# An earlier branch between two programs, a second buffer for squares, other units for the operand builds, and a new order at the end, in an 8-core layer kernel

## The chip, the cores and the metric

The kernel runs on all 8 cores of one Trainium2 chip, as one program that branches on the core's number. No core talks to another. The metric is the time on the device in microseconds of the slowest core; lower is better. Cores 0 to 3 are on one die, 4 to 7 on the other. Engines: PE is TensorE, ACT is ScalarE, DVE is VectorE, POOL is GpSimd, SP is SyncE, which only issues DMAs here.

## What is computed

One layer: a gated linear recurrence with its projections, a residual and a layer norm, then a quantized feed-forward part with a residual and a layer norm. x has 4 sequences of 2048 tokens and 2048 features; the weights of the first part are 2048 x 2048, those of the second 8192 x 2048 in 8-bit integers.

```
xn = rmsnorm(x) * rms_w
f  = sigmoid(xn Wf + bf);  z = (xn Wz) * sigmoid(xn Wzg)
h_t = f_t * h_(t-1) + z_t                       # along the sequence
y  = ((silu(xn Wga) * (xn Wgb)) * h) Wout + b   # then  y + x
x  = layernorm(x + y + x)
g, u = x Wg, x Wu          # weights (q - 128) * scale
x  = layernorm(x + (silu(g) * u) Wd)
```

## The kernel before

**Two roles.** A pair of cores shares a sequence. The even core (first role, "a") owns its first 1120 tokens, the odd core (second role, "b", `R.second`) the last 928. The recurrence runs along the tokens, so the odd core first computes f, zg and z of the first 1120 tokens for itself, scans them (L1282) and keeps only the last column as `carry`.

**Units.** The work on TensorE is a row of units, each one block of 256 output features against all tokens of the core. A unit (`product`, L707 to L740) is a Strassen step: seven products M5, M2, M3, M4, M1, M6, M7, each 16 matmuls (8 on an odd core's own tokens), M5 in one pair of PSUM banks, M2 in a second, M1 in the third, the other products added to them. VectorE makes five sums of weight blocks for the unit after (`weight_sums`, L1105) and ScalarE and VectorE take the results out: copies `t5`, `t2` (ACT L1052, L1054), their sum (DVE L1373), two outputs after M3 and M4 (ACT `c_out` or DVE), L1426 after M1, and two outputs after M6 and M7 (DVE L1458 and L1477; L1433 and L1436 in the last kind of unit). Before its M5 a unit waits for L1426 of the one before.

**Order.** Every engine has its list of instructions, written out in Python loops over the units `u`; semaphores tie them. The first 6 units (`tensor_first`, `scalar_first`, `vector_first`, some 100 us) use the first 1120 tokens on both roles and are the same code. Then each of the three engines branches on the core's number into `tensor_program`, `scalar_program`, `vector_program` of its role (L1589 to L1611). GpSimd and SyncE do the same after their own first parts. Units come as f, zg, z (a scan follows each z), then ga, gb per block; an odd core has 27 units of f, zg, z before its own; unit u has z where u mod 3 is 2. Then come 8 units "o" (output projection), and four times 8 gate and up units and 8 "d" units (down projection), whose partial sums `yb` go to memory and come back, except in the last 8 units "d".

**Own tokens of an odd core.** Between units 6 and 13 (`STAT_OWN0`) `own_stats` sums the squares of its own x: GpSimd loads a pair of blocks `xq` (L495), ScalarE squares each block into `sqo` (L1023), and TensorE adds it up with two groups of four small matmuls (L644). After that VectorE makes the root's inverse and TensorE spreads it. In units 18 to 25 (`BUILD0` + k) VectorE builds the operands of its own tokens, `scale_pair` (L1247 to L1256) and `combine` (L1241 to L1245): nine instructions per k, at the end of a unit's work, so after the scan where the unit has one. A load `xq` number k of this second round waits for build k-2.

**The end.** In a unit "d" with p >= 24 VectorE multiplies the four blocks of `yb` by a scale and adds the residual `xres` (L1450), four instructions after L1436. GpSimd adds t5 into both blocks of `ev` (L566, L567) before L1433 and L1436. `xres` is loaded by SyncE (L453), two buffers, and `yb` by GpSimd, when `s_yf` says that a buffer was used up. Then ScalarE squares the results (L970), TensorE sums them (L759) and, after a few small steps, transposes the results in 9 tiles (8 on odd cores; L785), ScalarE and VectorE scale them (L1089, L1570), and SyncE stores each half of a tile (L460).

Of the kernel before, what the change touches and what calls it, by code (L numbers as in the profile page):

```python
# [8 lines left out]
BF16 = mybir.dt.bfloat16  # L9
U8 = mybir.dt.uint8  # L10
AF = mybir.ActivationFunctionType
ALU = mybir.AluOpType
# [165 lines left out]
def build_program():  # L178
# [27 lines left out]
    def at(offset, name, shape, dt):  # L206
        return nc.alloc_sbuf_tensor_at(name, shape, dt, offset=offset)
# [15 lines left out]
    o_og = take(4 * TMAX)  # L223
# [70 lines left out]
    s_stat = sem("s_stat")  # L294
# [30 lines left out]
    for R in roles:  # L325

        o_xo, o_go = (o_rb, o_ra) if R.second else (o_ra, o_rb)
        R.o_xo, R.o_go = o_xo, o_go
        if R.second:
            R.xo_pre = first  # L330
        R.xo = at(o_xo, "xo_b", [128, 7, 8, R.H], BF16) if R.second else first
        R.go = at(o_go, "go_" + R.name, [128, 7, 8, R.H], BF16)
        R.yln = at(o_xo + 3 * 16 * R.H, "yln_" + R.name, [128, KD, R.T], BF16)
        R.fo = at(o_go, "fo_" + R.name, [128, 7, 8, R.H], BF16)
        R.ho = at(o_xo, "ho_" + R.name, [128, 7, 8, R.H], BF16)
        R.yfin = at(o_go, "yfin_" + R.name, [128, KD, R.T], BF16)
        o_late = o_go + 2 * KD * TMAX
        R.sq2 = [at(o_late + 2 * TMAX * j, f"sqf{j}_" + R.name, [128, R.T], BF16) for j in range(2)]
        R.xres = [at(o_late + 4 * TMAX + 8 * HMAX * j, f"xres{j}_" + R.name, [128, 4, HMAX], BF16)
                  for j in range(2)]  # L340
        R.tiles = R.tail_tiles()
        places = [o_xo + 8192 * j for j in range(7)] + [o_raw[0], o_raw[1]]
        R.to = [at(places[j], f"to{j}_" + R.name, [128, D], F32) for j in range(len(R.tiles))]
        if R.second:
            o_tail = o_rb + 7 * 16 * R.H
            R.xq = [at(o_tail + 4 * R.T * j, f"xq{j}", [128, 2, R.T], BF16) for j in range(2)]
            R.sqo = at(o_tail + 8 * R.T, "sqo", [128, R.T], BF16)
            R.st_own = [at(o_bt, "sto0", [128, R.n], F32), at(o_bt + 4 * R.n, "sto1", [128, R.n], F32),
                        at(o_tail + 10 * R.T, "sto2", [128, R.n], F32)]
            assert o_tail + 10 * R.T + 4 * R.n <= o_rb + REGION  # L350
            R.rb_own = at(o_og, "rb_own", [128, R.T], F32)

    def half(view, h, H):
        return view[:, h * H:(h + 1) * H]


    STAT_OWN0, STAT_FIN, STAT_SEL, BUILD0 = 6, 15, 16, 18
    L_STAT0, L_BUILD0 = 3, 15

    def operand(R, u, pos):  # L360
# [20 lines left out]

    def sel_base(R):

        return 8 + (12 if R.second else 0)

    def bc_counts(R):
        first = 4
# [34 lines left out]
    with nc.Block() as block:  # L422
# [218 lines left out]
        def tensor_program(t, R):  # L641
# [157 lines left out]
            def own_stats(u):  # L799

                if not R.second:
                    return
                k = u - STAT_OWN0
                if 0 <= k < 8:
                    for j in range(2):
                        t.wait_ge(s_sq, 32 + 2 * k + j + 1)
                        ins = stat_group(7, R.sqo[:], R.n, k == 0 and j == 0, k == 7 and j == 1)
                        if j == 0:
                            ins.then_inc(s_sel, 1)
                    ins.then_inc(s_stat, 1)  # L810
                if u == STAT_SEL:
                    t.wait_ge(s_fin, fin_counts(R)[1])
                    for c in range(4):
                        select(t, R.st_own[2][:], 6 + c // 2, R.n, c, (c % 2) * R.n)
# [88 lines left out]
        def scalar_program(a, R):  # L903
# [108 lines left out]
            def own_stats(u):  # L1012
                if not R.second:
                    return
                if STAT_OWN0 <= u < STAT_OWN0 + 8:
                    k = u - STAT_OWN0
                    a.wait_ge(s_xp[k % 2], 16 * (k // 2 + 1))
                    for j in range(2):
                        if j == 1:
                            a.wait_ge(s_sel, 8 + k + 1)  # L1020
                        elif k >= 1:
                            a.wait_ge(s_stat, 32 + k)
                        a.activation(R.sqo[:], R.xq[k % 2][:, j, :], AF.Square).then_inc(s_sq, 1)  # L1023
                if u == STAT_FIN:
                    a.wait_ge(s_fin, fin_counts(R)[0] + 1)
                    a.activation(R.st_own[1][:], R.st_own[0][:], AF.Sqrt).then_inc(s_sqrt, 1)
                if u == STAT_SEL + 1:
                    for c in range(2):
                        a.wait_ge(s_sel, 8 + 8 + 2 * c + 2)
                        a.activation(R.rb_own[:, 2 * c * R.n:(2 * c + 2) * R.n], ps[:, 6 + c, 0:2 * R.n], AF.Copy).then_inc(s_bc, 1)  # L1030

            for u in range(N_FIRST_UNITS, R.N):
# [171 lines left out]
        def vector_program(v, R):  # L1204
# [157 lines left out]
            def unit(u):  # L1362
# [53 lines left out]
                elif kind == "d" and p >= 8:  # L1416
# [4 lines left out]
                    v.wait_ge(s_mm, R.mm[u] + 4)  # L1421
                    v.tensor_tensor(cut(u, yb[slot][:, 2, 0:H]), psv(u, y), cut(u, yb[slot][:, 2, 0:H]), ALU.add).then_inc(s_c, 1)

                v.wait_ge(s_mm, R.mm[u] + 5)
                v.wait_ge(s_d, R.two[u] + 1)
                v.tensor_tensor(cut(u, tu), psv(u, z), cut(u, tu), ALU.subtract).then_inc(s_d, 1)  # L1426
# [2 lines left out]
                if kind == "d":  # L1429
                    slot = p % 2  # L1430
                    if p >= 8:
                        v.wait_ge(s_dp, 2 * (p - 8) + 1)
                        v.tensor_tensor(cut(u, yb[slot][:, 3, 0:H]), psv(u, x), cut(u, ev0), ALU.add).then_inc(s_e, 1)  # L1433
                        v.wait_ge(s_dp, 2 * (p - 8) + 2)
                        v.wait_ge(s_mm, R.mm[u] + 7)
                        v.tensor_tensor(cut(u, yb[slot][:, 0, 0:H]), psv(u, y), cut(u, ev1), ALU.add).then_inc(s_e, 1)  # L1436
                    else:
                        if p >= 2:
                            v.wait_ge(s_ys[slot], 16 * (p // 2))
                        v.tensor_tensor(cut(u, yb[slot][:, 3, 0:H]), psv(u, x), cut(u, tu), ALU.add).then_inc(s_e, 1)  # L1440
                        v.wait_ge(s_mm, R.mm[u] + 7)
                        v.tensor_tensor(cut(u, yb[slot][:, 0, 0:H]), psv(u, y), cut(u, tu), ALU.add).then_inc(s_e, 1)
                    if p >= 24:
                        q = p - 24
                        v.wait_ge(s_xll[q % 2], 16 * (q // 2 + 1))
                        v.wait_ge(s_e, R.two[u] + 2)
                        v.wait_ge(s_c, R.two[u] + 2)
                        for j, row, h in ((1, 0, 1), (2, 1, 0), (3, 1, 1), (0, 0, 0)):
                            i = q + 8 * row
                            v.scalar_tensor_tensor(half(R.yfin[:, i], h, H), yb[slot][:, j, 0:H], dsc[:, i:i + 1],  # L1450
                                                   R.xres[q % 2][:, j, 0:H], ALU.mult, ALU.add).then_inc(s_yf, 1)
                    return
# [72 lines left out]
            for u in range(N_FIRST_UNITS, R.N):  # L1525
                if u == R.u_ffn:
                    norm_finish(2)
                    v.wait_ge(s_bc, bc_counts(R)[2])
                unit(u)
                if R.second and u == STAT_FIN - 1:  # L1530
                    v.wait_ge(s_stat, stat_counts(R)[1])
                    rms_finish(v, ps[:, 7, 0:R.n], R.st_own, R.n, fin_counts(R)[0], sqrt_counts(R)[1])
                if R.second and 0 <= u - BUILD0 < 8:
                    k = u - BUILD0
                    if k == 0:
                        v.wait_ge(s_bc, bc_counts(R)[1])
                    v.wait_ge(s_xp[k % 2], 16 * (4 + k // 2 + 1))
                    scale_pair(R.xo, k, R.H, R.xq[k % 2][:, 0], R.xq[k % 2][:, 1], R.rb_own, xo_base(R)[0], 0)
# [49 lines left out]

        @block.tensor  # L1589
        def _(t):  # L1590
            tensor_first(t)
            with t.If((t.partition_id() & 1) == 0):
                tensor_program(t, roles[0])
            with t.Else():
                tensor_program(t, roles[1])

        @block.scalar
        def _(a):
            scalar_first(a)
            with a.If((a.partition_id() & 1) == 0):  # L1600
                scalar_program(a, roles[0])
            with a.Else():
                scalar_program(a, roles[1])

        @block.vector
        def _(v):
            vector_first(v)
            with v.If((v.partition_id() & 1) == 0):
                vector_program(v, roles[0])
            with v.Else():  # L1610
                vector_program(v, roles[1])  # L1611

    es.close()
# [93 lines left out]
```

## Time and profile before

The time is 2098.49 us, the median of 3 runs (2095.85 to 2098.9). The profiled execution took 2112.55 us, its slowest core (core 6) has a span of 2110.8 us from its first to its last instruction.

| engine, core 6 | busy us | share |
|---|---|---|
| PE | 2026.7 | 96% |
| PE weight load | 1633.7 | 77% |
| DVE | 1309.8 | 62% |
| ACT | 828.0 | 39% |
| POOL | 133.4 | 6% |

In rows of a timeline: start us, busy us, engine, line, operation, output<-inputs, shapes, count, and in square brackets the engine's idle time before it and what ended that. In rows of a wait: us in total, times, longest.

### The profile page before, as it was taken

Reading aid. Unit: us, or ns where it says so; the run is one execution under the profiler, and the core shown is the slowest. Engines: PE = TensorE matmul, PEld = TensorE weight load, DVE = VectorE, ACT = ScalarE, POOL = GpSimd, SP = SyncE. Lnnn points to the kernel's source line nnn. Section 1 sums busy time; section 2 is a strip of 40 time slices with the busy share of each in tenths; the row PEclk is TensorE's granted clock in tenths of the full one; section 3 lists DMA queues with packets and bytes.
Section 4 is the critical chain, followed back from the end, with each engine's and each line's share of the span. In section 5 each row is a group of like instructions: output and inputs, shape, how many; then the busy total and the mean of one; then the engine's idle time right before and its main releaser. Section 6 shows DMA issues by size and latency. Waiting matters only on the chain.

```text
span 2110.8 us, 42486 instructions; the slowest of 8 cores (2087.9 to 2110.8 us)
## 1 busy us (share of the span) xinstructions
PE 2026.7 (96%) x16844; PEld 1633.7 (77%) x16844; DVE 1309.8 (62%) x2054; ACT 828.0 (39%) x757; POOL 133.4 (6%) x176
## 2 busy tenths in 40 slices
PE   5899999999999979999999999999999999999994
PEld 3577888888877757888888888888888888888883
DVE  3765666666666586666446666556666555666773
ACT  4221222222223345444444444334444334444442
POOL 1000000000000000000000000220000220000220
PEclk9778999999999979999999999999999999999996
DMA  9333444444446314011341111552111552110435
GB/s 153 62 57 64 81 81 79 83 78 78 79 90 106 76 46 158 31 43 39 128 169 43 41 41 41 197 205 69 41 41 41 189 189 93 41 41 24 168 110 176
DMA packets 38089, 188.56 MB, mean 89 GB/s; under 512 B 5312, under 2 KB 5312, under 8 KB 25600
## 3 DMA queue, kind: packets, MB, share of 16 engines
q0 software_dynamic: 18368, 119.15, 23.7%
q1 hardware_dynamic: 19520, 66.60, 9.6%
q8 instruction: 142, 2.33, 0.5%
q14 instruction: 59, 0.48, 0.1%
HBM read 203.96 MB, written 41.29 MB: 116 GB/s over the span
## 4 chain that ended last, share of the span: by engine, by line
PE 91%; DVE 4%; DMA 2%; issue 1%; ACT 1%; POOL 0%; DVEq 0%; ACTq 0%; POOLq 0%
PE ps L737 86%; PE ps L685 2%; PE ps L599 2%; DMA xs<-x_first 1%; DMA raw<-wo 1%; DVE to_a L1570 0%; DVE wsum L1105 0%; DVE yln_a L1304 0%; DVE tt L1300 0%; DVE tt L1301 0%; DVE xo_first L1169 0%; DVE xo_first L1173 0%; PE ps L759 0%; PE ps L644 0%; PE ps L572 0%
## 5 line engine op out<-in xcount | busy, mean ns | idle before, releaser
L737 PE MATMUL ps<-fo_a,wsum 128*128 128x280 bf16 x4800 | 582.5, 283 | 1.8 <-DVE ho_a L1273 1.8
L737 PEld LDWEIGHTS ps<-fo_a,wsum 128*128 128x128 bf16 x4800 | 469.6, 98 | 104.4 <-issue 2.1
L933 ACT ACTIVATE raw<-wu,off 128x4096 bf16<-128x4096 uint8 x100 | 370.3, 3704 | 171.5 <-PE ps L737 157.8
L1105 DVE TENSOR_TENSOR wsum<-raw 128x1024 bf16<-128x1024 bf16 x685 | 423.0, 682 | 19.8 <-ACT raw L933 11.4
L737 PE MATMUL ps<-xo_first,wsum 128*128 128x280 bf16 x2960 | 374.8, 290 | 5.2 <-DVE og L1391 4.2
L737 PEld LDWEIGHTS ps<-xo_first,wsum 128*128 128x128 bf16 x2960 | 296.6, 100 | 77.5 <-issue 5.8
L737 PE MATMUL ps<-ho_a,wsum 128*128 128x280 bf16 x2560 | 311.0, 283 | 0.0
L737 PEld LDWEIGHTS ps<-ho_a,wsum 128*128 128x128 bf16 x2560 | 249.9, 98 | 55.4 <-issue 1.1
L1052 ACT ACTIVATE t<-ps 128x560 f32<-128x560 f32 x137 | 87.3, 637 | 462.9 <-PE ps L737 462.8
L1426 DVE TENSOR_TENSOR t<-ps,t 128x560 f32<-128x560 f32 x137 | 101.6, 742 | 245.1 <-PE ps L737 244.3
L737 PE MATMUL ps<-fo_a,raw 128*128 128x280 bf16 x1920 | 238.6, 283 | 0.0
L737 PEld LDWEIGHTS ps<-fo_a,raw 128*128 128x128 bf16 x1920 | 187.9, 98 | 40.9
L737 PE MATMUL ps<-xo_first,raw 128*128 128x280 bf16 x1184 | 156.1, 292 | 8.1 <-DVE xo_first L1173 7.1
L1458 DVE TENSOR_TENSOR ev<-ps,t 128x560 f32<-128x560 f32 x105 | 77.9, 742 | 130.6 <-PE ps L737 130.5
L1054 ACT ACTIVATE t<-ps 128x560 f32<-128x560 f32 x137 | 87.3, 637 | 166.4 <-PE ps L737 166.4
L737 PEld LDWEIGHTS ps<-xo_first,raw 128*128 128x128 bf16 x1184 | 118.2, 100 | 40.0 <-issue 11.5
L1373 DVE TENSOR_TENSOR t<-t,t 128x560 f32<-128x560 f32 x137 | 101.1, 738 | 64.5 <-ACT t L1054 64.3
L737 PE MATMUL ps<-ho_a,raw 128*128 128x280 bf16 x1024 | 127.3, 283 | 0.0
L737 PEld LDWEIGHTS ps<-ho_a,raw 128*128 128x128 bf16 x1024 | 100.2, 98 | 21.8
L1477 DVE TENSOR_TENSOR ev<-ps,t 128x560 f32<-128x560 f32 x105 | 77.8, 741 | 57.0 <-PE ps L737 53.0
L566 POOL TENSOR_TENSOR ev<-t,yb 128x560 f32<-128x560 f32 x24 | 32.7, 1362 | 752.7 <-DVE t L1426 752.7
L737 PE MATMUL ps<-go_a,wsum 128*128 128x280 bf16 x640 | 77.8, 283 | 0.0
(184 smaller groups left out, 1462.7 us busy)
## 6 DMA issues: line engine op xcount, KB each, us to landing
y_acc<-yb POOLq DMA_DIRECT2D x24, 1120.0 KB, 4.4
yb<-y_acc POOLq DMA_DIRECT2D x24, 1120.0 KB, 6.0
wu<-wg SPq DMA_DIRECT2D x34, 512.0 KB, 3.6
wu<-wu SPq DMA_DIRECT2D x34, 512.0 KB, 3.4
wu<-wdn SPq DMA_DIRECT2D x32, 512.0 KB, 3.3
raw<-wf POOLq DMA_DIRECT2D x8, 1024.0 KB, 8.1
raw<-wzg POOLq DMA_DIRECT2D x8, 1024.0 KB, 8.8
raw<-wz POOLq DMA_DIRECT2D x8, 1024.0 KB, 8.9
```

The lines of the kernel that those rows point to most:

```text
L566: g.tensor_tensor(ev[:, 0, 0:R.H], t5[:, R.so[u] % 2, 0:R.H], yb[slot][:, 3, 0:R.H], ALU.add).then_inc(s_dp, 1)
L599: return t.matmul(ps[:, R.bank(u, q), 0:NMAX], raw[R.raw_slot(u)][:, 2 * r + c, k, :], xs[:, R.block[u], k, c, h, :], start=(k == 0 and c ...
L685: return t.matmul(ps[:, R.bank(u, q), 0:w], raw[slot][:, 2 * r + c, k, :], quarter_operand(R, u, c, h, k), start=(k == 0 and c == 0), stop ...
L737: ins = t.matmul(ps[:, 2 * slot + b, 0:w], lhs, op[:, k, b * w:(b + 1) * w], start=(pos in (M5, M2, M1) and k == 0), stop=(k == 7), skip_g ...
L933: a.activation(raw[i % 2][:].rearrange("p a b c -> p (a b c)"), wu8[i % 2][:].rearrange("p a b c -> p (a b c)"), AF.Identity, bias=off[:, ...
L1052: a.activation(cut(u, t5[:, R.so[u] % 2, 0:H]), psv(u, x), AF.Copy).then_inc(s_t, 1)
L1054: a.activation(cut(u, t2[:, R.so[u] % 2, 0:H]), psv(u, y), AF.Copy).then_inc(s_t, 1)
L1105: v.tensor_tensor(W[:, i], A[:, one], A[:, two], op).then_inc(s_ws, 1)
L1373: v.tensor_tensor(tu, tu, t2[:, R.so[u] % 2, 0:H], ALU.add).then_inc(s_d, 1)
L1426: v.tensor_tensor(cut(u, tu), psv(u, z), cut(u, tu), ALU.subtract).then_inc(s_d, 1)
L1458: v.tensor_tensor(cut(u, ev0), psv(u, x), cut(u, tu), ALU.add).then_inc(s_e, 1)
L1477: v.tensor_tensor(cut(u, ev1), psv(u, y), cut(u, tu), ALU.add).then_inc(s_e, 1)
```

## The change

1. The three computing engines branch before their first part, and each side of the branch has its own copy of it.
2. `sqo` becomes two buffers; the second lies where `og` is later. ScalarE squares both blocks one behind the other, TensorE no longer signals after the first group, and the counts of `s_sel` are adapted.
3. The builds of own operands go to units given by a table: 0 and 1 in unit 18, 2 in 19, 3 and 4 in 21, 5 in 22, 6 in 24, 7 in 25.
4. In the last eight units "d" the two result instructions that need blocks 1 and 2 of `yb` come before L1426 (with the wait for `xres`), those that need 3 and 0 stay behind L1436.

```diff
-            R.sqo = at(o_tail + 8 * R.T, "sqo", [128, R.T], BF16)
+            R.sqo = [at(o_tail + 8 * R.T, "sqo0", [128, R.T], BF16), at(o_og, "sqo1", [128, R.T], BF16)]
...
-    STAT_OWN0, STAT_FIN, STAT_SEL, BUILD0 = 6, 15, 16, 18
+    STAT_OWN0, STAT_FIN, STAT_SEL = 6, 15, 16
+    BUILD_AT = {18: (0, 1), 19: (2,), 21: (3, 4), 22: (5,), 24: (6,), 25: (7,)}
...
-        return 8 + (12 if R.second else 0)
+        return 8 + (4 if R.second else 0)
...
-                        ins = stat_group(7, R.sqo[:], R.n, k == 0 and j == 0, k == 7 and j == 1)
-                        if j == 0:
-                            ins.then_inc(s_sel, 1)
+                        ins = stat_group(7, R.sqo[j][:], R.n, k == 0 and j == 0, k == 7 and j == 1)
...
+                    if k >= 1:
+                        a.wait_ge(s_stat, 32 + k)
                     for j in range(2):
-                        if j == 1:
-                            a.wait_ge(s_sel, 8 + k + 1)
-                        elif k >= 1:
-                            a.wait_ge(s_stat, 32 + k)
-                        a.activation(R.sqo[:], R.xq[k % 2][:, j, :], AF.Square).then_inc(s_sq, 1)
+                        a.activation(R.sqo[j][:], R.xq[k % 2][:, j, :], AF.Square).then_inc(s_sq, 1)
...
+                if kind == "d" and p >= 24:
+                    q = p - 24
+                    v.wait_ge(s_xll[q % 2], 16 * (q // 2 + 1))
+                    v.wait_ge(s_c, R.two[u] + 2)
+                    for j, row, h in ((1, 0, 1), (2, 1, 0)):
+                        i = q + 8 * row
+                        v.scalar_tensor_tensor(half(R.yfin[:, i], h, H), yb[p % 2][:, j, 0:H], dsc[:, i:i + 1],
+                                               R.xres[q % 2][:, j, 0:H], ALU.mult, ALU.add).then_inc(s_yf, 1)
                 v.wait_ge(s_mm, R.mm[u] + 5)
                 v.wait_ge(s_d, R.two[u] + 1)
                 v.tensor_tensor(cut(u, tu), psv(u, z), cut(u, tu), ALU.subtract).then_inc(s_d, 1)
...
                         q = p - 24
-                        v.wait_ge(s_xll[q % 2], 16 * (q // 2 + 1))
-                        v.wait_ge(s_e, R.two[u] + 2)
-                        v.wait_ge(s_c, R.two[u] + 2)
-                        for j, row, h in ((1, 0, 1), (2, 1, 0), (3, 1, 1), (0, 0, 0)):
+                        for j, row, h in ((3, 1, 1), (0, 0, 0)):
+                            v.wait_ge(s_e, R.two[u] + (1 if j else 2))
...
-                if R.second and 0 <= u - BUILD0 < 8:
-                    k = u - BUILD0
+                for k in BUILD_AT.get(u, ()) if R.second else ():
...
         def _(t):
-            tensor_first(t)
             with t.If((t.partition_id() & 1) == 0):
+                tensor_first(t)
                 tensor_program(t, roles[0])
             with t.Else():
+                tensor_first(t)
                 tensor_program(t, roles[1])
```

The branches of ScalarE and VectorE change in the same way.

## Rows read from the trace of the kernel before

**Rows 1.** Spans of all cores: us from first to last instruction, mean granted clock.

```profile
core 0: 2091.3 us, clock 0.979
core 1: 2092.6 us, clock 0.976
core 2: 2087.9 us, clock 0.978
core 3: 2097.2 us, clock 0.973
core 4: 2093.0 us, clock 0.979
core 5: 2093.7 us, clock 0.976
core 6: 2110.8 us, clock 0.966
core 7: 2107.6 us, clock 0.967
```

**Rows 2.** Waits of PE, core 1.

```profile
PE ps L644 <- ACT sqo L1023: 9.9, 8, 1.2
```

**Rows 3.** Timeline around the old branch: core 1 (first row), core 4 (two rows).

```profile
104.16 4.88 DVE L1282 TENSOR_TENSOR_SCAN hscan<-fgate,zval 128x1120 bf16<-128x1120 bf16 x2 [3.57 <-issue]
...
103.92 4.88 DVE L1282 TENSOR_TENSOR_SCAN hscan<-fgate,zval 128x1120 bf16<-128x1120 bf16 x2 [1.06 <-issue]
...
113.55 3.97 PE L737 MATMUL ps<-xo_first,wsum 128*128 128x280 bf16 x32 [0.80 <-DVE t L1426]
```

**Rows 4.** Timeline of core 1 around the build in unit 20.

```profile
334.42 0.70 DVE L1250 SCALAR_TENSOR_TENSOR xo_b<-xq,rw,rb_own 128x464 bf16<-128x464 bf16 x1
...
338.31 0.40 DVE L1245 TENSOR_TENSOR xo_b<-bt,xo_b 128x464 bf16<-128x464 bf16 x1
...
338.62 3.10 DVE L1105 TENSOR_TENSOR wsum<-raw 128x1024 bf16<-128x1024 bf16 x5
...
343.47 5.56 PE L737 MATMUL ps<-xo_first,wsum 128*128 128x280 bf16 x32 [2.75 <-DVE t L1426]
```

**Rows 5.** Timeline of core 6: unit "d" 24 (first row) and the last unit.

```profile
1958.52 0.73 DVE L1422 TENSOR_TENSOR yb<-ps,yb 128x560 f32<-128x560 f32 x1
...
2059.77 0.74 DVE L1426 TENSOR_TENSOR t<-ps,t 128x560 f32<-128x560 f32 x1 [2.10 <-PE ps L737]
...
2064.57 2.94 DVE L1450 SCALAR_TENSOR_TENSOR yfin_a<-yb,dsc,xres_a 128x560 bf16<-128x560 f32 x4 [0.17 <-DVE yb L1436]
```

**Rows 6.** Timeline of core 6 at the start: VectorE's first instructions.

```profile
12.84 3.22 DVE L1130 TENSOR_SCALAR raw<-raw,rw 128x256 bf16<-128x256 bf16 x16 [12.84 <-DMA sel<-sel_f]
```

**Rows 7.** Timeline of core 1 in the last unit.

```profile
2055.42 2.54 DVE L1450 SCALAR_TENSOR_TENSOR yfin_b<-yb,dsc,xres_b 128x464 bf16<-128x464 f32 x4 [0.17 <-DVE yb L1436]
```

**Rows 8.** Loads of xres by SyncE, core 6: durations, first and last issue, landing.

```profile
L453 SPq DMA_DIRECT2D xres_a<-x_ln x7: 326/326/424, 1950.7 to 2024.9; - x7
...
DMA to landing us min/median/max: 3.6/3.8/6.5
```

**Rows 9.** Windows while stores run, core 4, then core 0; last: DMA share, GB/s.

```profile
core 4: us, PE busy (x) PEld busy (x) DVE busy (x) ACT busy (x) POOL busy (x), PEclk, DMA share, GB/s
2060.00:2069.00 9.00, 7.60 (x104) 6.73 (x101) 7.66 (x6) 7.05 (x6) 0.00 (x0) 0.87 1.02 402
2069.00:2087.00 18.00, 0.02 (x1) 0.00 (x0) 1.47 (x2) 1.27 (x2) 0.00 (x0) 0.60 1.02 287
...
2069.00:2084.00 15.00, 0.00 (x0) 0.00 (x0) 0.00 (x0) 0.00 (x0) 0.00 (x0) 0.56 1.02 316
```

**Rows 10.** Timeline: issue of the output's store, core 4, then core 5.

```profile
2058.70 19.14 SPq L460 DMA_DIRECT2D out<-to_a  x18
...
2067.11 13.61 SPq L460 DMA_DIRECT2D out<-to_b  x16
```

**Rows 11.** DMA issues of core 6: count, KB each, median us to landing.

```profile
xs<-x_first POOLq DMA_DIRECT2D x16, 280.0 KB, 31.6
```

More of the change, by code:

```diff
@@ L1028, in own_stats @@
                     for c in range(2):
-                        a.wait_ge(s_sel, 8 + 8 + 2 * c + 2)
+                        a.wait_ge(s_sel, 8 + 2 * c + 2)
                         a.activation(R.rb_own[:, 2 * c * R.n:(2 * c + 2) * R.n], ps[:, 6 + c, 0:2 * R.n], AF.Copy).then_inc(s_bc, 1)
@@ L1598, in _ @@
         def _(a):
-            scalar_first(a)
             with a.If((a.partition_id() & 1) == 0):
+                scalar_first(a)
                 scalar_program(a, roles[0])
             with a.Else():
+                scalar_first(a)
                 scalar_program(a, roles[1])
@@ L1606, in _ @@
         def _(v):
-            vector_first(v)
             with v.If((v.partition_id() & 1) == 0):
+                vector_first(v)
                 vector_program(v, roles[0])
             with v.Else():
+                vector_first(v)
                 vector_program(v, roles[1])
```

## The prediction, made before the changed kernel was run

> **What bounds the kernel now.** I read the spans of the eight cores first. The time is that of the slowest core, and the cores run two programs: even cores (0, 2, 4, 6) own 1120 tokens, odd cores own 928 and also compute the first 1120 tokens' scan inputs. In the profiled execution cores 6 and 7 ended last, at 2110.8 and 2107.6, with a granted clock of 0.966 and 0.967 against 0.973 to 0.979 elsewhere. Of the six undisturbed cores the even ones ended at 2087.9 to 2093.0 and the odd ones at 2092.6 to 2097.2 [rows 1]. The reported time of that execution is 2112.55, so 1.75 lies outside the span of 2110.8. Core 3 with it makes 2097.2 + 1.75 = 2098.95, and the median of the runs is 2098.49. I take it that the runs looked like this execution without the disturbance of cores 6 and 7, and that an **odd** core set the time. What the change takes from the odd cores therefore counts only down to the even cores; below that only what the even cores lose counts. So each part is costed for both kinds of core.
>
> TensorE is busy nearly throughout on either kind, so an edit pays only where TensorE stands still: the waits of PE give these places, the timelines around them what is queued in front, and at the end the windows over the output's store.
>
> **Squares of own tokens (odd cores only).** Each of eight units has two groups of small statistics matmuls; the second waits for ScalarE's second square, because there is one buffer. PE waited 9.9 us for it, in 8 pieces of 1.2 [rows 2]. With two buffers both squares run one behind the other, right after the copies of products M3 and M4, and PE still has M1, M6 and M7 ahead of it (48 matmuls, some 5.8 us at full clock by 3.97 for 32 [rows 3]). Two squares of about 1 us lie beside them. ScalarE also comes earlier to the last two outputs of the unit. Odd: **-9.9**. Even: 0.
>
> **Own operands in units without scans (odd only).** One build is nine VectorE instructions, from 334.42 to 338.71, so 4.3 us; it stood between the scan of unit 20 and the five weight sums (3.1 us) that unit 22 needs, and PE then stood 2.75 us. The 32 matmuls behind the stall took 5.56 us, partly at the lower clock level (1.2 GHz), where they take 3.97 at 2.4 GHz [rows 3, 4]. This occurs twice (units 20 and 23), and 4.3 us less on VectorE exceeds the 2.75 in both: -5.5 for the stalls, -3.1 for the clock after them. In return units 18 and 21 hold two builds, 8.6 us, plus 3.1 of weight sums and four 0.74 us combinations: 14.7 against 13.3 us for 112 matmuls (3.97 x 3.5) [rows 3 to 5]. At most 1.4 us each can surface; part of the unit before is still to be used up and units 19 and 22 are 3 us below full, so I take 0.4 each, +0.8. Each build also releases a load on GpSimd's queue: load k waits for build k-2, and the weights of unit k+19 are queued behind it. In the new order build k-2 is still nearly a unit ahead of build k, whose data waits for it, and the weights queued behind are those of a unit three ahead, so none is late. Odd: **-7.8** (-5.7 to -8.6).
>
> **The early branch.** Before the scan VectorE stands 3.57 us on an odd core (branch taken) and 1.06 on an even one (not taken) [rows 3]. On odd cores PE waits for that scan through a ScalarE output: **-3.4** (its full 3.57 to 2.5). On even cores the scan has cover: PE stood 0.80 us on core 4 for VectorE's L1426, the third thing behind the scan [rows 3]; core 2 showed less than half of it, cores 0 and 6 nothing. Even: **-0.8** on core 4, 0 to 0.8 elsewhere. The branch now stands at the start, where VectorE is idle for 12.84 us until its first constants and weights land [rows 6]; ScalarE and TensorE start computing later still. I cost it at nothing there. Without that cover it would cost the same 1.06 or 3.57.
> The Trainium skill ("Runtime: NRT & Kernel Launch", Instruction fetch mechanics) says that a taken branch out of the prefetched window forces a DMA fetch of the target before execution goes on. That speaks against this move, since the fetch now falls among the bulk loads; what it would do is a rival below.
>
> **Finished blocks' results first (both).** In unit 31 VectorE ends with L1436, then after 0.17 us runs four L1450 instructions in 2.94 us, and the square, the statistics and the whole tail hang on the last [rows 5]. Two of the four need only blocks that were finished at L1422. They move ahead of L1426, where VectorE stands 2.10 us for PE; they need 0.17 + 1.47 = 1.64 of it. Hidden with 0.46 to spare on even cores. Behind L1436 remain two, and the first of them needs no fresh write, so the 0.17 goes too. Even: **-1.64** (-1.2 if the gap comes back, and -1.2 too if the cover is short by 0.4). Odd: four take 2.54 [rows 7], so 1.27 + 0.17 = **-1.44**. In units 24 to 30 the same pair delays L1426 and all that waits for it (GpSimd's L566 and L567, L1433, the next unit's M5) by at most its own 1.64 us; PE has M6 and M7 (3.9 us) before M5 asks, so nothing. The wait for the residual moves forward as well: in unit 24 its transfer is issued at 1950.7 and took at most 6.5 us, so it is there at 1957.2, and L1422 started at 1958.52 [rows 5, 8]. One us of cover; the worst landing is the one I used.
>
> **What is late next: the output's store.** Each core ends with a store that runs long after its last arithmetic: 1120 x 2048 x 4 bytes = 9.18 MB on an even core. Alone it runs at 402 GB/s (22.8 us); from 2069 to 2087, when its partner core 5 stored too, core 4 got 287; core 0 got 316 from 2069 to 2084 beside core 1 [rows 9]. Core 4's store began at 2058.70, core 5's at 2067.11 [rows 10]. Core 4 lost 18 x 115/402 = 5.1 us to this. After the change core 5 is some 22.5 us earlier (9.9 + 7.8 + 3.4 + 1.4), its store begins at 2044.6 and core 4's at 2056.3. By then 4.7 of core 5's 7.6 MB are out; the other 2.9 MB at 287 GB/s are 10 us of overlap, which cost core 4 2.9 us. Gain **-2.2** on core 4 (0 if the overlap stays as long as it was, -5.1 if none is left). Core 0 in the same way: 15 x 86/402 = 3.2 us lost before, about 1.4 after. Core 2 was nearly free of overlap because core 3 was late, and loses some 2 us now.
> The Trainium skill ("HBM Reference", Specifications (TRN2)) says that the two cores of a pair share a memory's bandwidth: about 425 GB/s alone and 358 each when both stream. The trace has 402 alone, but 287 and 316 in the overlap [rows 9]. By the page's two figures core 4 would gain about 1 us here in place of 2.2, and the time would be 2091.
>
> **Sum.** Odd: 9.9 + 7.8 + 3.4 + 1.4 = 22.5 less, 2097.2 becomes 2074.7: out of the race. Even: core 4, 2093.0 - 1.64 - 0.80 - 2.2 = 2088.4; core 0, 2091.3 - 1.64 - 1.8 = 2087.9; core 2, about the same. With 1.75 outside the span: **2090 us**, 8.4 below the median. The disturbed execution itself would go from 2110.8 to about 2106 by the same terms.
>
> **The rivals.**
> A. The even cores were as late as the odd ones in the runs. Rows 1 show core 6 above core 7, and pairs differ by up to 9 us, so the assumption of the first paragraph may fail in part. Then only an even core's terms count, and without overlap gain that is 1.6 to 4.6: 2094 to 2097. Chance 0.22.
> B. No overlap is left at the store, as the odd cores gain more or the even ones start later: a further 2.9, 2085 to 2087. Chance 0.06.
> C. The branch's fetch at the start is stuck behind the first loads, as a fetch from memory shares the DMA engines with them. The x_first transfers took a median of 31.6 us from issue to landing [rows 11]; a fetch that waited as long would end 31.6 - 12.84 = 18.8 us beyond the cover. On odd cores alone this eats 18.8 of 22.5 and the time is 2095; on even cores too it gives 2090 + 18.8 = 2109, **slower** than before. It decides from a fetch of about 12.8 + 8.4 = 21 us. Against it: constants issued in the same microseconds are in by 12.84, and straight code is fetched through the same stretch now. Chance 0.03 for each kind.
> D. The clock of cores 6 and 7 [rows 1] comes into the measured runs, for instance because odd TensorEs pause less: core 6 was 17.8 above core 4, so 2106 to 2108. Core 7, with its pauses, had the same clock as core 6 without them, which speaks against a link. Chance 0.04.
> E. The change doesn't do what it says (new stalls in the double units or a late buffer keep odd cores above 2090): 2090 to 2098. Chance 0.05.
>
> **How the numbers follow.** The forecast has 0.57, its own range 2087.5 to 2093. The range 2086 to 2096.5 takes in A to its upper part and half of B, and leaves out some 0.18. Faster by over 0.2% (about what a measurement of this kernel can tell from no change, 4.2 us, so below 2094.3): the forecast, B, a fifth of A, half of E and of C's odd case, 0.71. Slower by over 0.2%: 0.07. Within: 0.22.
>
> **What would show it.** Right: the spans have every odd core 15 us or more below its even partner; no PE wait for L1023; no 2.75 us stall of PE behind L1426 near 343 and 388; VectorE's pause before the first scan gone; two L1450-type instructions between L1422 and L1426, two behind L1436 and the square 1.6 us sooner after it; even stores at 402 GB/s for most of their length. Wrong: an even core as late as 2095 at full clock, a first VectorE instruction later than 12.84, or a pause over 2.1 us that ends after L1426's place in unit 31.

## The result and the profile after

The changed kernel takes **2090.72 us** (median of 11 runs); the kernel before beside it took 2098.07 (11 runs). The ratio is 0.9967, with a 95% interval of 0.9958 to 0.9975: 0.33% faster, some 7 us. The forecast was 2090.0. The profiled execution took 2090.87, its slowest span is 2089.1, so 1.77 lies outside. (Some executions have cores that ran at a lower clock than usual, such as cores 6 and 7 of [rows 1]: the medians below include them, the means of spans leave out such cores, and counts of executions leave out those with such a core.)

The spans of all cores, answering to [rows 1]:

```profile
core 0: 2087.3 us, clock 0.980
core 1: 2067.6 us, clock 0.981
core 2: 2089.1 us, clock 0.978
core 3: 2066.4 us, clock 0.979
core 4: 2087.3 us, clock 0.979
core 5: 2066.0 us, clock 0.982
core 6: 2088.7 us, clock 0.979
core 7: 2069.0 us, clock 0.979
```

Every odd core is 20 to 23 us below its even partner. The waits of PE on core 1, longest first, answer to [rows 2]:

```profile
PE ps L600 <- DVE raw L1127: 16.4, 1, 16.4
PE ps L738 <- DVE xo_first L1170: 9.4, 8, 1.6
PE ps L738 <- DVE t L1431: 7.2, 4, 5.2
PE ps L738 <- DVE og L1388: 5.2, 1, 5.2
```

None is for a square of own tokens. In the timeline of PE, core 1, the two groups of four small matmuls, one for each buffer, now run one behind the other without idle time (one row, x8, and the row behind it). The other rows are the places of the builds and answer to [rows 4]:

```profile
114.52 0.38 PE L645 MATMUL ps<-sqo,ones 128*32 128x232 bf16 x8
114.83 3.99 PE L738 MATMUL ps<-xo_first,wsum 128*128 128x280 bf16 x32
...
301.59 3.97 PE L738 MATMUL ps<-xo_first,wsum 128*128 128x280 bf16 x32 [0.66 <-DVE t L1431]
311.63 7.79 PE L738 MATMUL ps<-xo_first,wsum 128*128 128x280 bf16 x64 [0.34 <-DVE zval L1378]
342.95 3.97 PE L738 MATMUL ps<-xo_first,wsum 128*128 128x280 bf16 x32 [0.65 <-DVE t L1431]
```

Both stalls of 2.75 us are gone. What is left stands in the units with two builds, and behind it 32 matmuls take 3.97 us, so the clock stayed at 2.4 GHz. VectorE's first scan on core 1 (answers to [rows 3]), and ScalarE's first instructions there:

```profile
104.42 4.87 DVE L1279 TENSOR_TENSOR_SCAN hscan<-fgate,zval 128x1120 bf16<-128x1120 bf16 x2
```

```profile
10.32 1.28 ACT L884 ACT_TABLE_LOAD   x1 [10.32 <-issue]
11.62 0.20 ACT L884 ACTIVATE warm<-ones 128x1 f32<-128x1 bf16 x1
```

The pause before the scan has gone, and ScalarE of the odd cores now starts late. One sign that the prediction named for being wrong did appear: VectorE's first instruction is at 13.96 to 14.88 us on the eight cores, later than the 12.84 of [rows 6]. It was a poor sign, since 12.84 was core 6 alone; in the profiles of kernels with the old branch the first instruction is at 12.79 to 14.70.

The old branch also stopped TensorE itself, and the prediction did not see that. PE of core 1 between its first part and the scan, in the kernel before:

```profile
92.21 6.58 PE L737 MATMUL ps<-xo_first,wsum 128*128 128x280 bf16 x32 [10.87 <-DVE xo_first L1171]
...
110.00 6.22 PE L737 MATMUL ps<-xo_first,wsum 128*128 128x280 bf16 x32 [5.06 <-ACT fgate L999]
```

In the changed kernel these matmuls begin at 85.10 us, right behind the last ones of the first part, and the second wait is gone as well:

```profile
104.64 4.22 PE L738 MATMUL ps<-xo_first,raw 128*128 128x280 bf16 x18 [1.04 <-DVE xo_first L1170]
108.71 5.88 PE L738 MATMUL ps<-xo_first,wsum 128*128 128x280 bf16 x48
```

The last unit of core 6, VectorE, answers to [rows 5]:

```profile
2037.63 1.51 DVE L1427 SCALAR_TENSOR_TENSOR yfin_a<-yb,dsc,xres_a 128x560 bf16<-128x560 f32 x2
2039.63 0.74 DVE L1431 TENSOR_TENSOR t<-ps,t 128x560 f32<-128x560 f32 x1 [0.49 <-PE ps L738]
...
2043.53 0.74 DVE L1441 TENSOR_TENSOR yb<-ps,ev 128x560 f32<-128x560 f32 x1 [0.67 <-POOL ev L568]
2044.18 1.51 DVE L1453 SCALAR_TENSOR_TENSOR yfin_a<-yb,dsc,xres_a 128x560 bf16<-128x560 f32 x2
```

Two results stand in the gap and 0.49 of it is left. The windows over the store of core 4 (last two columns: DMA share, GB/s) answer to [rows 9]:

```profile
2060.00:2066.00 6.00, 4.71 (x74) 4.14 (x74) 5.75 (x5) 5.28 (x5) 0.00 (x0) 1.00 1.03 359
2066.00:2072.00 6.00, 1.63 (x27) 1.31 (x24) 3.38 (x3) 3.04 (x3) 0.00 (x0) 0.94 1.03 411
2072.00:2078.00 6.00, 0.00 (x0) 0.00 (x0) 0.00 (x0) 0.00 (x0) 0.00 (x0) 0.50 1.02 406
```

From 2066 on, when core 5 is through (its span is 2066.0), core 4 moves 406 to 411 GB/s. (That the spans of two cores start at the same moment is taken for granted here, as in the prediction; that the rate rises just where the partner's span ends speaks for it.) The issues of the store on core 5, then on core 4 (of [rows 10]):

```profile
2043.34 17.27 SPq L461 DMA_DIRECT2D out<-to_b  x16
...
2058.78 21.08 SPq L461 DMA_DIRECT2D out<-to_a  x18
```

### The profile page after: what moved, and what is told of

It is laid out like the page before. It is cut to its first block, busy times and chain, and to the rows that moved or that the text cites. A ratio compares the mean times of both kernels' runs of the same rounds, so it can differ in the third digit from the quotient of the medians.

```text
span 2089.1 us, 42494 instructions; the slowest of 8 cores (2066.0 to 2089.1 us)
## 1 busy us (share of the span) xinstructions
PE 2002.5 (96%) x16844; PEld 1622.1 (78%) x16844; DVE 1309.8 (63%) x2054; ACT 828.0 (40%) x757; POOL 133.4 (6%) x176
## 4 chain that ended last, share of the span: by engine, by line
PE 91%; DVE 4%; DMA 2%; issue 1%; ACT 1%; POOL 0%; DVEq 0%; ACTq 0%; POOLq 0%
PE ps L738 86%; PE ps L686 2%; PE ps L600 2%; DMA xs<-x_first 1%; DMA raw<-wo 1%; DVE to_a L1572 0%; DVE wsum L1102 0%; PE ps L573 0%; DVE xo_first L1170 0%; DVE yln_a L1301 0%; DVE tt L1297 0%; DVE tt L1298 0%; DVE xo_first L1166 0%; PE ps L760 0%; PE ps L645 0%
## 5 line engine op out<-in xcount | busy, mean ns | idle before, releaser
L738 PE MATMUL ps<-xo_first,wsum 128*128 128x280 bf16 x2960 | 361.7, 284 | 6.3 <-DVE og L1388 4.5
L738 PEld LDWEIGHTS ps<-xo_first,wsum 128*128 128x128 bf16 x2960 | 290.2, 98 | 71.6 <-issue 7.3
L738 PE MATMUL ps<-xo_first,raw 128*128 128x280 bf16 x1184 | 151.3, 286 | 9.3 <-DVE xo_first L1170 9.3
```

What stands on the lines that cost most here:

```text
L738: ins = t.matmul(ps[:, 2 * slot + b, 0:w], lhs, op[:, k, b * w:(b + 1) * w], start=(pos in (M5, M2, M1) and k == 0), stop=(k == 7), skip_g ...
```

## The experiments

In each, the kernel before ran beside the other kernels on the same chip, and spans are means over cores and executions, with a standard error of 0.3 to 0.5 us. A difference of two such means has some 0.5. The even and odd cores of the kernel before are at 2090.5 and 2092.5 in the first set of runs (the next four kernels), 2091.3 and 2093.0 in the second, 2090.6 and 2093.0 in the third (e_odd, e_latebranch).

**Which cores set the time before: c_before**, the kernel before without an edit.

> The kernel before once more, for the spans of all eight cores in every one of its runs. My theory (the odd cores set the time of the kernel before): in most runs the slowest core is an odd one, some 2094 to 2098, and the slowest even one 2 to 5 us below it. Rival (the even cores were as late as the odd ones): the slowest even core is within 1 us of the slowest odd one on the mean, and the gain of the change comes from the even cores alone.

Median 2097.07, ratio 0.998 [0.9937, 1.0023]; even 2091.2, odd 2093.0. Over the 33 executions of the kernel before that count in the three sets, the slowest core is an odd one in 31. The assumption of the prediction's first paragraph holds, but the distance is small: the latest odd core is at 2094.9 on the mean, the latest even one at 2092.9.

**Squares alone: e_squares.**

```diff
-            R.sqo = at(o_tail + 8 * R.T, "sqo", [128, R.T], BF16)
+            R.sqo = [at(o_tail + 8 * R.T, "sqo0", [128, R.T], BF16), at(o_og, "sqo1", [128, R.T], BF16)]
...
```

> Only the two buffers for the squares of own tokens. Theory: on odd cores PE's wait for the second square (9.9 us) is gone, and their spans are 9.9 us shorter than in the kernel before, less what the stores then share; even spans are unchanged but for the store's overlap (0 to -2). The time is then set by the even cores: -3 to -5 us. Rival (nothing else frees the odd cores: VectorE becomes late behind the scans, as every unit is 1.2 us shorter): odd spans less than 6 us shorter.

Odd cores 2081.9 (10.6 less), even 2091.1 (no change). Only two executions count (2095.4 and 2093.8), so there is no ratio; the spans carry the verdict, those of the odd cores with a standard error of 0.9.

**Builds alone: e_builds.**

```diff
-    STAT_OWN0, STAT_FIN, STAT_SEL, BUILD0 = 6, 15, 16, 18
+    STAT_OWN0, STAT_FIN, STAT_SEL = 6, 15, 16
+    BUILD_AT = {18: (0, 1), 19: (2,), 21: (3, 4), 22: (5,), 24: (6,), 25: (7,)}
...
```

> Only the new table of builds. Theory: both stalls of 2.75 us behind L1426 are gone with the slow matmuls after them, and units 18 and 21 give back 0.4 us each: odd spans 7.8 us shorter (5.7 to 8.6). In the profile of the whole change the units with two builds gave back 0.66 + 0.34 and 0.65 + 0.26 us, so by that 7.0 is likelier. Even spans unchanged but for the store. Rival (the stalls only move to other units): less than 4.

Median 2096.35, ratio 0.9959 [0.9913, 1.0004]; odd 2087.5, 5.0 less, where more was expected; even 2090.7.

**Branch alone: e_branch.**

```diff
-            tensor_first(t)
             with t.If((t.partition_id() & 1) == 0):
+                tensor_first(t)
                 tensor_program(t, roles[0])
...
```

> Only the branch ahead of the first part. Theory: odd spans 3.4 us shorter, even spans 0 to 0.8 shorter, the first VectorE instruction as before (12.8 to 14.5), since the later start of ScalarE on odd cores (10 us in the profile of the whole change, 2.7 before) lies under the first loads. Rival (the fetch at the start costs part of it): first matmuls at 16 us or later where they were at 15.4, and odd spans less than 2.5 shorter, even spans up to 1 us longer.

Median 2113.46, ratio 1.0016 [0.9969, 1.0063], which decides nothing. The spans do: odd 2088.7, 3.8 less; even 2089.1, 1.3 less. Rival C, a fetch that outlasts the cover, is out. TensorE's stop behind the first part (10.87 us on core 1 before) is gone here too, on all eight cores, though only the branch was moved.

**Tail alone: e_tail.**

```diff
+                if kind == "d" and p >= 24:
+                    ...
+                    for j, row, h in ((1, 0, 1), (2, 1, 0)):
...
-                        for j, row, h in ((1, 0, 1), (2, 1, 0), (3, 1, 1), (0, 0, 0)):
+                        for j, row, h in ((3, 1, 1), (0, 0, 0)):
...
```

> Only the new order of the four result instructions in the last eight units. Theory: even spans 1.64 us shorter, odd ones 1.44, the pause of VectorE before L1426's place in the last unit shrinks from 2.10 to about 0.5 and nothing else moves. Rival (the tail is bound by the store, which starts earlier but ends no sooner, since the partner core's store starts earlier too): under 0.5 us of it arrives at the end.

Median 2096.09, ratio 0.9995 [0.9969, 1.0021]: alone it is within the noise, since odd cores set the time. Even 2089.1, 2.2 less; odd 2092.3, 0.7 less.

**The cost of the partner's store: e_before_nostore and e_nostore.** The first is the kernel before, the second the changed one, both with this edit on the odd cores:

```diff
+                    if R.second and (j or lo):
+                        continue
...
```

> The kernel before, but odd cores leave out their store of the output except the first half tile, so only the even cores' stores run at the end. Theory (the partner's store takes bandwidth from the even core's): even spans 3 us shorter on the mean (by the windows 3.2 on core 0, 0.7 on core 2, 5.1 on core 4, 3.1 on core 6), their store at 402 GB/s throughout. Rival (the even store is bound by its own queue and issues): even spans within 0.5 of the kernel before. Odd spans are shorter by most of the length of their store and say nothing.

> The changed kernel, with the odd cores' store left out in the same way. It measures what overlap is left after the change. My prediction had 2.9 us of loss left on core 4 and 1.4 on core 0. The windows of the changed kernel's profile, 291 to 365 GB/s for two slices of 3 us on core 0, read like 1.1 us on the mean, so even spans 1.1 us shorter than in the changed kernel. Rival as before: 0.

The first: median 2092.35, ratio 0.9973 [0.9961, 0.9985], even 2088.0, **3.3 less**. The second: median 2088.1, ratio to the kernel before 0.9961 [0.9946, 0.9977], which does not tell it from the changed kernel's 0.9967; even 2083.9. The windows of core 4 in the second (columns as above):

```profile
2060.00:2066.00 6.00, 4.21 (x64) 3.64 (x64) 5.87 (x5) 5.51 (x5) 0.00 (x0) 1.00 1.02 398
2066.00:2072.00 6.00, 0.00 (x0) 0.00 (x0) 0.65 (x1) 0.50 (x1) 0.00 (x0) 0.73 1.03 399
2072.00:2078.00 6.00, 0.00 (x0) 0.00 (x0) 0.00 (x0) 0.00 (x0) 0.00 (x0) 0.50 1.03 396
```

Without a partner the rate stays at 396 to 399 GB/s. That the partner's store slows the even core is shown by taking it away.

**Odd edits alone: e_odd**, squares and builds, no instruction of an even core changed.

> The kernel before with the two odd-core edits alone, the second buffer of squares and the double builds; branch and tail as before, and no instruction of an even core changed. Odd cores: from 2092.5 to 2076.9 if the edits add up as measured singly (10.6 and 5.0), to 2074.8 if as predicted (9.9 and 7.8). Even cores: if the odd core's stores slow those of its neighbour, they end sooner though nothing of theirs is changed, by 1 to 3 us (2090.8 to about 2088.6; the predicted gain was 2.2 on core 4), and the time is about 2092.5. Rival: the neighbour's stores cost the even cores nothing until they are gone altogether; then the even cores stay at 2090.8 and the time is 2094.5.

Median 2113.29, ratio 0.9974 [0.9924, 1.0025]; the three executions that count took 2094.1 to 2094.3. Odd 2074.5, 18.5 less. Even 2090.2, only 0.4 less, within the error: **the number is the rival's**. Its reason is not, as the partner's store does cost the even cores something in this kernel. The windows of core 4 show it:

```profile
2060.00:2066.00 6.00, 4.18 (x64) 3.57 (x64) 5.88 (x5) 5.51 (x5) 0.00 (x0) 1.00 1.05 308
2066.00:2072.00 6.00, 0.00 (x0) 0.00 (x0) 0.53 (x1) 0.38 (x1) 0.00 (x0) 0.72 1.03 321
2072.00:2078.00 6.00, 0.00 (x0) 0.00 (x0) 0.00 (x0) 0.00 (x0) 0.00 (x0) 0.50 1.02 373
```

The stores still meet, only earlier: the slow windows have moved from the even store's end [rows 9] to its beginning. How much of the two stores overlaps is worked out further below.

**All but the branch: e_latebranch**, the changed kernel with the branch behind the first part again (e_branch's diff reversed).

> The changed kernel with the branch put back to where it stood, after the first 16 units; squares, builds and tail as changed. If the branch's price is what the single edit showed (odd cores 3.8 us sooner, even cores 1.3), the odd cores' mean span goes from 2068.7 to about 2072.5 and the even cores' from 2087.2 to about 2088.2, and since the even cores end last, the time is about 2091.2 (before 2098). The stop of 3.57 us at the scan of an odd core is back. A second question is the start: with the early branch the first VectorE instruction of every core was at 13.96 to 14.88 us and ScalarE of the odd cores began at about 10 us; if that is the branch's doing, they go back to 12.8 to 14.5 us and to 2.8 us here. Rival: the early branch only moved its cost to the start; then the odd cores end at 2068.7 here too, and the time is 2090.4.

Median 2092.31, ratio 0.9958 [0.9908, 1.0008]. Odd 2072.7, even 2087.8. Beside the changed kernel's means over its 11 runs (even 2087.2, odd 2068.7, another set of runs) the branch is worth 4.0 on odd cores and 0.6 on even ones, the latter hardly more than the error. ScalarE of the odd cores starts at 2.73 to 2.88 us again. The pause before the scan on core 5 is back, and so is TensorE's stop behind the first part (9.0 to 13.0 us on the odd cores, 2.7 to 3.6 on the even ones):

```profile
108.15 4.88 DVE L1279 TENSOR_TENSOR_SCAN hscan<-fgate,zval 128x1120 bf16<-128x1120 bf16 x2 [3.50 <-issue]
```

**A try at more: e_split1112.** Odd cores now have 18 us to spare, so 8 tokens of each even core go to its partner. (The buffers keep their old lengths, and some begin at other places than before; cut here.)

```diff
-T0, T1 = 1120, 928
+T0, T1 = 1112, 936
...
```

> The changed kernel with 1112 instead of 1120 tokens on even cores and 936 instead of 928 on odd ones. By the theory the even cores now set the time with 18 us of room on the odd ones. A unit of 13.45 us for 1120 tokens is 0.012 us per token, and an even core has 150 of its units on its own tokens: 8 tokens less are 14 us less, 2073 for the even spans. Odd cores gain 8 tokens in some 144 units and lose 8 in 27: +11, 2080. Time about 2082 to 2083. Rival (row lengths of 278 and 556 break a fast form of VectorE or a DMA's size, so that its instructions take longer): VectorE's L1105 place is unchanged, but others get over 5% longer and the time stays above 2088.

Median 2110.9, ratio **1.0067 [1.0047, 1.0087]**: slower, with even cores at 2105.9 and odd ones at 2095.8. Neither theory covers it. VectorE's forms kept their price: a combination took 736 ns in place of 742. The largest group of matmuls on core 4, changed kernel (first) and e_split1112:

```profile
L738 PE MATMUL ps<-fo_a,wsum 128*128 128x280 bf16 x4800 | 582.5, 283 | 1.8 <-DVE ho_a L1270 1.8
```

```profile
L739 PE MATMUL ps<-fo_a,wsum 128*128 128x278 bf16 x4800 | 587.3, 282 | 1.8 <-DVE ho_a L1271 1.8
```

As many matmuls with two columns fewer are busy 4.8 us longer: 122.4 in place of 121.4 ns each, though they should be 0.8 ns shorter, as 464 columns against 280 (195.9 and 119.2 ns from start to start) make 0.42 ns a column. From start to start the 280-column matmuls stand 119.1 to 119.2 ns apart throughout; at 278 one in four takes 117.4 and three take 121 to 122. An odd core's matmuls went from 195.9 (464 columns) to 196.7 for one half of the columns and over 200 for the other. On an even core that is 1.0 ns for each of 16,240 large matmuls, 16 of the 18.7 us. One thing fits: 280 and 464 bf16 columns are 560 and 928 bytes, whole multiples of 16, and 278 and 468 (556 and 936) are not, so pieces begin at other offsets. That was argued, not tried; the buffers' other places are a rival, and no other split was run.

## Why the prediction held, and where it didn't

The trace gives each stage by itself: the start of the 1st large matmul, the stretches from there to the start of the 505th, of the 1345th (the squares lie in this one), the 1905th, the 2577th (the builds) and to the end of the last, and the tail from there to the end of the span, us, mean over the cores of one profile.

```
odd cores      first  to 505  squares  to 1905  builds    rest   tail
c_before        15.7   104.5    113.0     76.0    89.1  1655.9   38.2
e_squares       15.5   103.2    103.0     75.4    88.2  1657.4   39.6
e_builds        15.9   105.2    113.0     76.3    82.6  1656.2   40.2
e_branch        16.0    99.7    113.1     75.7    88.9  1656.1   40.0
e_odd           15.5   103.6    103.0     75.2    82.6  1657.9   38.2
after           16.1    98.2    103.0     76.3    82.6  1656.1   34.9

even cores     end of last large product   tail
c_before                          2042.1   48.4
e_tail                            2042.3   45.6
e_before_nostore                  2043.0   44.9
e_odd                             2041.4   48.5
e_latebranch                      2042.5   45.0
after                             2044.5   43.6
e_nostore                         2041.3   42.9
```

**What sets the time: right.** The odd cores did before in 31 of 33 executions, the even cores do after in all nine. But core 4's 2093.0 of [rows 1] was taken as its usual span; the mean of even cores is 2090.5 to 2091.3, the latest of the four 2092.9. So the start of the even sum was a latest core, not a mean one. That it fitted was luck in part: the time asks for the latest core, and core 4 happened to stand where the latest one does on the mean: 2092.9 before and 2088.6 after, 4.3 less against the forecast's 4.6.

**Squares: right.** Forecast 9.9; the stage went from 113.0 to 103.0. Alone the edit gave 10.6 in the span, with an error of 0.9.

**Builds: right in the mechanism, 1.3 too much.** Forecast 7.8 with bounds 5.7 to 8.6; the stage went from 89.1 to 82.6, 6.5. The term mis-sized is the give-back of the double units: 0.4 each was taken, and the rows show 0.66 + 0.34 = 1.0 in the first and nearly the same in the second, so 1.9 in place of 0.8; the slack of units 19 and 22 does not help VectorE, which is behind at the end of the double unit itself. Alone in the kernel the edit gave 5.0 in the span, as the odd core's tail is 2.0 longer there (40.2 against 38.2): its store then lay beside its partner's for longer (26.9 us against 22.8, table below). That link is read from single profiles, not tried by itself.

**Branch: right in sum, with two terms left out.** Forecast 3.4 odd, 0 to 0.8 even; measured 3.8 and 4.0 odd, 0.6 (in the full change) and 1.3 (alone) even, each with an error of 0.5. The place of VectorE's stop and its 3.57 us were right.

What the text did not have is TensorE's own stop at its own branch. Over the eight profiles with the old branch PE stands 6.6 to 13.0 us on odd cores (mean 10.8) and 0.9 to 6.7 on even ones (3.9) between the first part and the next products, and 0.0 in the four with the early branch. It stood among the waits of the kernel before, put down to L1171 of VectorE, and the prediction passed over it. It cost little by itself, because VectorE is busy with the operands that PE needs next up to 103 us with either place of the branch. But it was followed by the wait of 5.06 us for the scan, and the 32 matmuls behind that took 6.22 us on core 1, at a granted clock of 0.61, in place of 3.97. That is 2.2 us for the clock (2.0 on the mean over the odd cores of the eight profiles, 0 to 2.9), a term that the prediction counted for the builds and not here. So the stretch up to the 505th matmul is 4.8 shorter in e_branch (104.5 to 99.7), not 3.4.

The start was costed at nothing. ScalarE of the odd cores begins at 9.3 to 11.7 us in place of 2.8, and the first matmul of all cores stands at 16.1 us on average over the four profiles with the early branch, against 15.65 over the eight without: **0.45 us**. At the last matmul of the first part 0.3 us of that is left, with an error of 0.2, so nothing is near enough. The 12.84 us of cover did its work with 1 to 3.5 us to spare on ScalarE; a fetch of 10 us was nearer to rival C's point of decision than the text gave it credit for. On these traces a taken branch costs VectorE 3.5 us in mid-kernel [rows 3], TensorE 10.8 there, and ScalarE 7.6 at the start, beneath the first loads. The Trainium skill ("Runtime: NRT & Kernel Launch", Instruction fetch mechanics) says that a taken branch out of the prefetched window forces a DMA fetch before execution goes on. The rows agree in that the side that takes the branch stands longer (3.57 against 1.06, 10.8 against 3.9); they show the stop and not the fetch.

**Tail edit: right.** From L1441's start to the square's start is 2.25 us on core 6 where it was 3.94, so 1.69 against 1.64 forecast. Between the two kernels without the partner's store the even tail is 2.0 shorter (44.9 to 42.9), and the same edit alone took 2.2 off the even span, some of it by less overlap (table below).

**Store overlap: the mechanism was right, its size was not.** Forecast: the loss shrinks with the overlap, 5.1 to 2.9 on core 4, 3.2 to 1.4 on core 0, and core 2 loses some 2 us. What an even core loses to its partner is its tail less the tail without a partner's store, 44.9, or 42.9 with the tail edit. The overlap is the time in which both stores run, from the later first issue to the earlier end of a span. Means over the pairs of one profile, us:

```
              overlap   loss of the even core
e_builds         26.9    5.0
e_branch         25.8    4.5
e_squares        24.2    4.5
c_before         22.8    3.5
e_tail           19.7    2.7
e_odd            18.9    3.6
e_latebranch     18.1    2.1
after             8.9    0.7
```

The loss goes with the overlap. Over 34 pairs of cores (these and the three of [rows 1] at the usual clock) the line through the points rises by 0.26 us per us and meets zero at 8 us, with a scatter of about 1 us. (A slowed store ends later and so overlaps longer; with fixed lengths for both stores the slope is 0.30 and the zero at 7.) In the changed kernel cores 0, 2 and 4 have 6.6 to 9.6 us of overlap and lose -0.4 to 0.4, while core 6 has 12.1 and loses 2.5.

This also explains e_odd. There the odd cores were 18.5 us earlier, but the overlap went only from 22.8 to 18.9: before, the odd store lay over the second half of the even one, and in e_odd it lies over its beginning. On core 4 the overlap is 19.3 us in e_odd (core 5 issues at 2050.41 and ends at 2075.2, core 4 issues at 2055.87) and 7.2 in the changed kernel (core 5 ends at 2066.0, core 4 issues at 2058.78). So the first 18.5 us that the odd core came forward took 4 us off the overlap, and the last 6, with the even cores' tail edit, took 9.

The terms that were mis-sized are the two ends of that subtraction: on core 4, 10 us of overlap and 2.9 of loss were left by the forecast, and 7.2 and none by the trace; core 2 lost 0.4 in place of 2. On the mean the gain is 2.8 us (3.5 to 0.7), where the forecast had 2.2 for core 4, 1.8 for core 0 and a loss for core 2. Rival B, that no overlap is left, came true in effect on three of the four pairs.

The Trainium skill ("HBM Reference", Specifications (TRN2)) has about 425 GB/s for one core and 358 each for two. The runs have 396 to 411 for an even core alone and 277 to 359 beside its partner, so the second store costs more here than by the page.

By the spans the changed kernel's even cores still lose 3.3 us (2087.2 against 2083.9 in e_nostore, on another chip), by the tails of one profile 0.7. The rest lies ahead of the tail, where the last large product ends at 2044.5 against 2041.3. It is not the odd store: of these 3.2 us, 2.8 are there at the end of the first part (85.6 against 82.8 us on the mean of the even cores), 1970 us before any store. That part is the same code in both kernels, and it ends at 83.3 in e_branch's profile; why it was late in this execution stays open, and with it how much of the 3.3 us is chance.

**In sum**, even cores: odd edits 0.4, tail edit with what it frees of the overlap 2.4 (2090.2 to 2087.8), branch 0.6, together 3.4 of mean span, and 4.3 of the latest core. Odd cores: 24.3 (2093.0 to 2068.7) against 22.5. The time came within 1 us of the forecast with terms that were off on both sides: the overlap gained more than forecast, the tail edit 2.0 in place of 1.64, while the branch gave the even cores 0.6 and the profile taken shows them late from the first part on. That these nearly cancel is luck; that the odd cores drop out of the race and the even ones then set the time is not. Of the 24 us from the odd cores the time kept 7: the latest even core was only 2 us behind the latest odd one, and the rest is what the even cores themselves gained.

## What to carry to other kernels

With two programs on the cores, cost every edit for each, and start the sum from the latest core of several executions, since a single profile gives one draw for each core. Ask where two cores' stores meet before giving a price to bringing one forward: what counts is the overlap before and after, and 18.5 us forward took only 4 us off it here. Where a branch stands, look at every engine that takes it, since a wait that the profile puts down to another engine can be the branch itself. Before moving tokens between cores, look at the byte length of a matmul's columns, as a split that was 0.7% less work took 0.8% more time on TensorE.

## What the runs showed of the hardware that was not expected

- A taken branch at the very start lets ScalarE begin at 9.3 to 11.7 us in place of 2.8, while the first loads run. In mid-kernel its own branch stopped VectorE for 3.5 us and TensorE for 6.6 to 13.0; not taken, for 0.9 and for 0.9 to 6.7.
- 278-column matmuls are slower than 280-column ones at the same granted clock: 120.2 against 119.2 ns from start to start. An even core's large products after the builds took 1695.0 us in place of 1681.8.
- An even core's store runs at 396 to 411 GB/s alone and at 277 to 359 beside its partner's; it loses about 0.26 us per us of overlap beyond the first 8.
